# Attention: products of probabilities and values issued for two steps together

**Profiler page.** One profiled execution on the slowest core, in us unless ns is written; L12 is line 12 of the kernel. 1 busy time (PEld: TensorE's weight loads), 2 busy tenths in 40 slices (PEclk: granted clock), 3 DMA queues, 4 the chain that ended last, 5 costly groups with the idle time before them and its releaser, 6 DMA issues. The chain is left out here.

```text
span 2003.4 us, 40944 instructions
## 1 busy us (share of the span) xinstructions
PE 1866.4 (93%) x10820; PEld 996.3 (50%) x10820; DVE 1572.9 (79%) x4744; ACT 1047.1 (52%) x2217; POOL 534.6 (27%) x553
## 2 busy tenths in 40 slices
PE   7888779999999999999999999967999999999997
PEld 4455414444444434344344344335777777777765
DVE  7767568887978878788788788527888888888875
ACT  3444406676766667666666667743433433343331
POOL 5666520000000000000000000023555465555543
PEclk9989959999999999999999999989999999999998
DMA  5977792343443525253444432010010001001000
GB/s 166 256 196 206 213 199 44 61 71 64 68 70 62 86 46 86 46 86 61 71 65 66 70 62 44 2 40 11 11 43 21 21 21 42 21 21 42 10 11 32
DMA packets 129326, 140.98 MB, mean 70 GB/s; under 512 B 15840, under 2 KB 99936, under 8 KB 129120
## 3 DMA queue, kind: packets, MB, share of 16 engines
q1 hardware_dynamic: 129120, 138.53, 32.8%
HBM read 87.37 MB, written 50.33 MB: 69 GB/s over the span
## 5 line engine op out<-in xcount | busy, mean ns | idle before, releaser
L797 ACT ACTIVATE pt<-st 128x512 f32<-128x512 f32 (+3 forms) x1536 | 661.5, 494 | 380.9 <-PE st L722 296.4
L852 DVE CUSTOM_DVE_ANT_0 masked<-mx,future 128x384 bf16<-128x384 f32 (+3 forms) x1024 | 467.3, 486 | 113.5 <-PE mx L696 110.4
L719 PE MATMUL st<-qp,kp 99*128 99x512 bf16 (+3 forms) x1536 | 506.3, 336 | 29.2 <-issue 22.9
L696 PE MATMUL mx<-kp,qp 96*128 96x512 bf16 (+3 forms) x1536 | 517.6, 342 | 15.9 <-DVEq L956 9.2
L857 DVE TENSOR_REDUCE mxc<-mx 128x1 f32<-128x512 f32 x512 | 318.5, 682 | 61.1 <-PE mx L696 52.5
L737 PE MATMUL oo<-pt,vg 128*32 128x512 f32 (+3 forms) x3072 | 329.3, 501 | 0.2
L719 PEld LDWEIGHTS st<-qp,kp 99*128 99x128 bf16 x1536 | 150.8, 98 | 283.6 <-ACT pt L797 200.0
L696 PEld LDWEIGHTS mx<-kp,qp 96*128 96x128 bf16 x1536 | 152.3, 99 | 207.4 <-DVE mxc L852 62.8
L722 PE MATMUL st<-identb,future 128*128 128x128 bf16 x1024 | 222.9, 224 | 0.0
L833 POOL TENSOR_TENSOR wy<-wraw,winv 128x160 f32<-128x160 f32 x28 | 12.8, 458 | 743.4 <-DVE winv L923 743.4
L1222 PE MATMUL psum<-wdT,hT 128*128 128x256 f32 (+1 forms) x768 | 190.7, 390 | 0.0
(11 more groups left out here) (119 smaller groups left out, 2228.3 us busy)
## 6 DMA issues: line engine op xcount, KB each, us to landing
qk_parts<-parts SPq DMA_DIRECT2D x128, 192.0 KB, 3.0
qp<-qk_parts SPq DMA_DIRECT2D x192, 128.0 KB, 4.1
kp<-qk_parts SPq DMA_DIRECT2D x192, 128.0 KB, 6.6
v_padded<-vp SPq DMA_DIRECT2D x64, 256.0 KB, 4.0
vg<-v_padded SPq DMA_DIRECT2D x32, 512.0 KB, 8.8
xin<-in_x SPq DMA_DIRECT2D x16, 512.0 KB, 4.3
xres<-in_x SPq DMA_DIRECT2D x16, 512.0 KB, 4.2
out<-x SPq DMA_DIRECT2D x16, 512.0 KB, 3.2
```

The lines of the kernel that those rows point to most:

```text
L696: pe.matmul(MX[i % BANKS][:, 0:w], qp[g][0:ROWS, j, qt * P:(qt + 1) * P], kp[g][0:ROWS, j, k0:k0 + w], start=True, stop=True).then_inc(pie ...
L719: mm = pe.matmul(bank[:, 0:w], kp[g][0:ROWS + MROWS, j, kt * P:(kt + 1) * P], qp[g][0:ROWS + MROWS, j, q0:q0 + w], start=True, stop=not diag)
L797: act.activation(pt[:, s % RING, j, 0:w], ST[i % BANKS][:, 0:w], ACT.Exp, scale=EXP_SCALE).then_inc(exp_done, 1)
L852: red = dve.tensor_tensor_reduce(out=masked[:, i % BANKS, 0:w], in0=src, in1=future[:, QUAD - w:], scale=1.0, scalar=MASKED, op0=ALU.add, ...
```

**Old kernel.**

- Time, median of 3: 2004.91 us (2002.25 to 2006.08)
- Span of the profiled execution: 2003.4 us
- TensorE matmul busy: 1866.4 us (93%)
- VectorE busy: 1572.9 us (79%)
- ScalarE busy: 1047.1 us (52%)
- Sums of values (L737), TensorE: 329.3 us busy, 3072 records
- Scores (L719), TensorE: 506.3 us busy, 1536 records
- Pieces (L696), TensorE: 517.6 us busy, 1536 records
- First and last sum of values: 303.5 and 1318.1 us

**Task.**

```python
scores = jnp.einsum('bhqd,bhkd->bhqk', q, k) * scale
scores = jnp.where(causal[None, None], scores, -jnp.inf)
probs = jax.nn.softmax(scores / TEMP, axis=-1)
probs = probs * gate
out = jnp.einsum('bhqk,bhkd->bhqd', probs, v)
```

**Patch.** The sums no longer come behind every step. Behind the scores of each even step come those of the two steps before it; behind an odd step come none. The first two sums of a group come at its step 2, the last two behind step 0 of the next group, and those of the very last group at the end. ScalarE's and VectorE's instructions, their waits and all buffers are as before.

```diff
@@ group() of TensorE
-                        if s:
-                            sums(b, k, s - 1)
-                        elif not first(b, k):
-                            sums(b, k - 1, NSTEP - 1)
+                        if s % 2 == 0:
+                            for r in (s - 2, s - 1):
+                                if s:
+                                    sums(b, k, r)
+                                elif not first(b, k):
+                                    sums(b, k - 1, NSTEP + r)
                         if s == TURN1 and not first(b, k):
                             turn_sums(b, k - 1, 1)
                         if s == TURN0:
@@ behind the last group
                 run(pe, group)
+                sums(B - 1, NG - 1, NSTEP - 2)
                 sums(B - 1, NG - 1, NSTEP - 1)
                 turn_sums(B - 1, NG - 1, 1, last=True)
```

**Estimate beforehand.** The prediction took TensorE to set the pace in wide unmasked steps, with the engines near balance. Waits at full banks of 45 us less 35 us of saved switches made it 10 us slower: 2015 us, range 1982 to 2045.

**After the run.** The kernel now needs 3.4% more time.

The changed kernel takes 2071.61 us (median of 4, 2068.19 to 2075.69) against 2005.49 us for the kernel before beside it: 66 us more, a ratio of 1.0341 with a 95% interval of 1.0319 to 1.0364. That lies outside the range.

The account below looks back on a forecast made before the run.

Parts of the forecast that it names:

- the side: Whole kernel: slower than before, chance 0.51; faster was given 0.36 and same 0.13.
- the three engines are close to balance: Attention: in 300 us TensorE is booked 292.4, VectorE 252.4 and ScalarE 200.5 us.
- TensorE sets the pace of the wide steps: Wide steps without a mask: heads follow after 0.44 us; VectorE needs 0.61 us a piece and catches up during sums.
- fewer switches between scores and sums save time: Attention: two sums in a row save 0.18 us; six pairs in each of 32 groups make 35 us less.
- The fixed part of a sum: Sums of values: about 0.2 us each is fixed, besides 0.21 us for every 128 columns.
- the size of the waits: Behind doubled pauses: TensorE runs into full banks, costing 1.4 us a group, 45 us in all.
- 0.17 us of lag on each of eight heads: Eight heads behind a doubled pause: VectorE falls back this much on each, 1.4 us in all.
- What comes on top: Eight heads behind a pause: VectorE's weight and maxima work adds to its 1.4 us lag; no separate size given.
- The way to the other side: Attention: three banks cover the 1.4 us lag, TensorE never waits, switches saved count in full; about 1972 us.

**Why the prediction had the side right and the size wrong.**

The main cause of the 66 us: during a doubled pause VectorE and ScalarE run out of work (2.0 and 2.2 us idle behind one, where 1.0 and 1.3 stood before). Then eight heads come without a pause, and TensorE, which issues scores and pieces in order, stands in front of banks that one of the two has not read yet (each has three). Sorted from the traces, TensorE's waits rise from 1.38 to 4.95 us in each of 32 groups, which is 114 us; the pauses shrink by 1.46 us a group, 47 us. The difference, 68 us, is close to the 66 measured. With VectorE's maxima taken over half their columns the change cost 35 us instead of 66, with ScalarE's exponentials over half their columns 57, with both 4.5, which lies within the intervals. So the loss comes from what the two engines have to read out of the banks, and not from the pause by itself.

- That the three engines are close to balance, and that TensorE sets the pace of the wide steps at 0.44 us a head, was right: 0.43 to 0.44 us are found in the changed kernel where no bank is full, and between two starts VectorE needs 0.60 us for a wide piece and ScalarE 0.48 for a wide exponential.
- That fewer switches between scores and sums save time was right, and a little small: 0.18 us a pair and 35 us in all were forecast, and 1.46 / 6 = 0.24 us a pair and 47 us came. The page TensorEngine Tiling (Array Packing) of the Trainium skill says under Key Properties that TensorE drains when the tiling mode changes; the sums here use 32 columns of the array and the scores 128, and the traces agree in direction with 0.24 us for each pair. They don't part a drain from the start of a sum behind it. The fixed part of a sum was read from lengths whose ends are modelled (0.2 us); from the starts it is 0.14 us.
- The step that failed is the size of the waits: 1.4 us a group and 45 us were forecast, and 3.57 us and 114 us came. The mechanism was named, but its price was worked out for VectorE's plain maxima in wide steps alone (0.17 us of lag on each of eight heads), with its other work left as something that comes on top, and the lag of one run of eight heads stood for a whole group, which has six pauses.
- What comes on top is probably the larger part. VectorE's row sums, the negation and splitting of the maxima and the weights' scales and rounding stand at fixed heads of steps 3, 6, 7, 8 and 9. Before, a sum behind every step was a pause of up to 1 us in which VectorE could catch up; now these jobs and the pieces pile up in one run of eight heads. TensorE waits 1.27 us at step 8, 0.91 at step 10 and 0.63 at step 4, against 0.37, 0.12 and none. That these jobs set the places is read from the trace; with the maxima over half their columns, waits were left at just steps 4 and 8 (0.44 and 0.39 us). Moving the jobs was not tried, so their share of the waits is not shown.
- ScalarE was not in the price at all, and no reason was given; it was booked for 200 of 300 us. It made 1.19 of the 3.57 us: with 0.48 us for a wide head it has little to spare against TensorE's 0.44, and its copy of a finished half (0.48 us until its next start) falls into steps 1 and 5, at step 5 with 0.23 us for the weights in most groups, so that, as the trace has it, steps 2 and 6 find its banks full.
- The way to the other side, that three banks cover the lag and the saved switches count in full (given as about 1972 us; 2005 - 35 is 1970), did not come true even with both engines reading half the columns: 1.14 us of new waits a group then stood against 1.42 us of shorter pauses, and the time was the same within the intervals.

**What to carry to other kernels.**

A pause of one engine is the time in which its partners catch up, and a few banks carry only as much work over it as they hold (here three heads, of 0.60 us each for VectorE and 0.48 for ScalarE). Ahead of merging pauses, price the run between two of them, not only the pause: for each partner its work in the whole run, side jobs at their places included, less what the banks hold, against the producer's own time. And price every partner: with two of them late, lightening one alone gave back 31 us or 9 us of the 66 here, lightening both 62.

**What was not expected of the hardware.**

Two sums in a row cost less than two apart by more than the forecast 0.18 us. In the kernel before, a sum of 512 columns takes 1.00 us from its first start to what follows (999.59 to 1000.59) and one of 384 takes 0.78 (1016.98 to 1017.76):

```profile
999.59 1.07 PE L737 MATMUL oo<-pt,vg 128*32 128x512 f32 x8
...
1000.59 0.39 PE L719 MATMUL st<-qp,kp 99*128 99x512 bf16 x1
...
1017.76 0.66 PE L747 MATMUL misc<-ident,oT 128*128 128x128 f32 x4
```

In the changed kernel the two took 1.65 us in one go (1029.98 to 1031.63). By the medians of all sums in both traces that is 0.14 us less for each pair (1.64 against 1.00 + 0.78 us for 512 and 384 columns, 0.79 against 0.57 + 0.36 for 256 and 128). Ahead of the first sum behind a piece of 512 columns stand 0.10 us in both kernels beyond the piece's columns, and this gap is gone ahead of the second one. Together these are the 0.24 us for each of six pairs.
